# Six products with one adjacency: square blocks in alternating sweeps, each split once for two products

**Profiler page.** One profiled execution on the slowest core, in us unless ns is written; L12 is line 12 of the kernel. 1 busy time (PEld: TensorE's weight loads), 2 busy tenths in 40 slices (PEclk: granted clock), 3 DMA queues, 4 the chain that ended last, 5 costly groups with the idle time before them and its releaser, 6 DMA issues.

```text
span 1222.2 us, 17773 instructions
## 1 busy us (share of the span) xinstructions
PE 1207.1 (99%) x5376; PEld 954.0 (78%) x5376; DVE 1040.0 (85%) x930; ACT 888.2 (73%) x1030; POOL 3.0 (0%) x10
## 2 busy tenths in 40 slices
PE   7999999999999999999999999999999999999997
PEld 5778878787887887787878778778777787877875
DVE  3899998988988998888876878779887989898996
ACT  6877777777777767777867677767677677777774
POOL 0000000000000000000000000000000000000000
PEclk9999999999999999999999999999999999999999
DMA  7799998989999998798888899899988989899994
GB/s 273 268 334 349 359 333 315 339 320 343 344 340 347 343 338 311 259 315 289 295 303 292 316 340 344 315 351 319 323 303 305 311 281 345 296 334 327 353 330 158
DMA packets 106315, 386.92 MB, mean 317 GB/s; under 512 B 11936, under 2 KB 11936, under 8 KB 106272
## 3 DMA queue, kind: packets, MB, share of 16 engines
q1 hardware_dynamic: 104976, 382.25, 87.6%
q0 software_dynamic: 576, 2.10, 0.5%
q10 hardware_dynamic: 720, 2.03, 0.5%
HBM read 384.24 MB, written 2.10 MB: 316 GB/s over the span
## 4 chain that ended last, share of the span: by engine, by line
PE 96%; DVE 1%; DMA 1%; ACT 1%; issue 1%; POOL 0%; DVEq 0%; POOLq 0%; SPq 0%; ACTq 0%
PE acc L659 79%; PE acc L570 8%; PE centered L570 3%; PE g_psum L608 3%; PE centered L592 2%; PE centered L625 1%; PE g_psum L625 1%; DMA raw<-adj_tiles 1%; DVE a_low L541 1%; DMA x<-x_t 0%; ACT scratch L350 0%; PE g_psum L606 0%; DVE scratch L499 0%; DVE g_low L467 0%; ACT a_high L405 0%
## 5 line engine op out<-in xcount | busy, mean ns | idle before, releaser
L541 DVE TENSOR_TENSOR a_low<-raw,a_high 128x1024 fp32r<-128x1024 f32 x720 | 850.4, 1220 | 120.9 <-ACT a_high L405 108.6
L405 ACT ACTIVATE a_high<-raw 128x1024 fp32r<-128x1024 f32 x720 | 758.0, 1063 | 259.8 <-PE acc L659 154.9
L659 PE MATMUL acc<-a_high,g_high 128*128 128x512 f32 x1440 | 477.3, 413 | 1.4 <-DVE a_low L541 0.8
L659 PE MATMUL acc<-a_low,g_high 128*128 128x512 f32 x1440 | 445.1, 390 | 0.0
L659 PE MATMUL acc<-a_high,g_low 128*128 128x512 f32 x1440 | 443.9, 389 | 0.0
L659 PEld LDWEIGHTS acc<-a_high,g_high 128*128 128x128 f32 x1440 | 268.1, 188 | 85.8 <-issue 31.8
L659 PEld LDWEIGHTS acc<-a_high,g_low 128*128 128x128 f32 x1440 | 270.3, 188 | 58.1
L659 PEld LDWEIGHTS acc<-a_low,g_high 128*128 128x128 f32 x1440 | 270.2, 188 | 57.9
L530 DVE TENSOR_TENSOR h<-h,raw 128x1024 f32 (+1 forms) x104 | 126.6, 1217 | 0.0
L570 PE MATMUL acc<-kept,g_whole 128*128 (+1 forms) x192 | 90.1, 591 | 0.0
L570 PEld LDWEIGHTS acc<-kept,g_whole 128*128 128x128 f32 x192 | 36.1, 188 | 28.4 <-issue 25.0
(11 more groups left out here) (57 smaller groups left out, 244.1 us busy)
## 6 DMA issues: line engine op xcount, KB each, us to landing
raw<-adj_tiles SPq DMA_DIRECT2D x720, 512.0 KB, 5.2
kept<-adj_tiles SPq DMA_DIRECT2D x8, 512.0 KB, 6.6
out_t<-x POOLq DMA_DIRECT2D x4, 512.0 KB, 5.1
x<-x_t ACTq DMA_DIRECT2D x3, 512.0 KB, 11.0
x<-x_t SPq DMA_DIRECT2D x1, 512.0 KB, 5.5
w<-weights ACTq DMA_DIRECT2D x1, 448.0 KB, 6.9
b<-biases ACTq DMA_DIRECT2D x1, 2.0 KB, 8.0
```

The lines of the kernel that those rows point to most:

```text
L405: nc.scalar.activation(a_high[:, k % SPLIT_SLOTS, :], raw_tile(j), ACT.Copy).then_inc(high_ready, 1)
L541: nc.vector.tensor_tensor(a_low[:, slot, :], raw_tile(j), a_high[:, slot, :].bitcast(F32), ALU.subtract).then_inc(low_ready, 1)
L659: step = nc.tensor.matmul(y[:, s:s + BANK], g, a[:, slot, s:s + BANK], start=j == 0 and part == 0, stop=False)
```

**Timings so far.**

- median of 3 runs: 1224.17 us
- profiled execution, span: 1222.2 us
- PE (TensorE matmul): 1207.1 us, 99%
- DVE (VectorE): 1040.0 us, 85%
- ACT (ScalarE): 888.2 us, 73%
- POOL (GpSimd): 3.0 us, 0%
- DMA queue of the tiles: 382.25 MB, 87.6% of 16 engines
- chain that ended last: PE 96%, DVE, DMA, ACT and issue 1% each
- mean granted TensorE clock: 0.999

**Reference program.**

```python
h = relu(layernorm(x));  x = x + relu(adj @ (h @ W0) + b0)               # product 0
h = relu(layernorm(x));  h = relu(adj @ (h @ W1) + b1)                   # product 1
x = x + relu(adj @ (h @ W2) + b2)                                        # product 2
h = relu(layernorm(x));  t1 = adj @ h                                    # product 3
t2 = 2 * (adj @ t1) - h                                                  # product 4
x = x + h @ K0 + t1 @ K1 + t2 @ K2 + b3
h = relu(layernorm(x));  x = x + (adj @ h) / rowsum(adj) @ W3            # product 5
```

**Modification.** Adjacency is cut in 64 blocks of 512 x 512 (8 x 8). A sweep goes over the blocks of a product, the next in the opposite order of rows; a block marked `b` is used for product s and at once for product s + 1 (as far as the rows of `g` that it needs are ended), `n` is a use for the next product of a block still held, `m` a use for product s alone. All tiles are streamed; no tile is kept and none multiplied in float32. The product comes first and the weight after it (`post`), so that an epilogue has tokens on partitions: mean and variance by VectorE's `bn_stats` and `bn_aggr`, weight by TensorE, bias and residual by VectorE. Early sums of the next product that have to leave PSUM are saved in `partial`. GpSimd adds the degrees' sums from the raw blocks of the second and third product. The order of each engine's instructions comes from a list schedule computed when the kernel is built, with assumed costs. All loops are unrolled.

```diff
-WHOLE = [15, 31]
-RAW_SLOTS = 6
-SPLIT_SLOTS = 5
+ROWS = 512
+BLOCKS = N // ROWS
+KT = ROWS // P
+RAW_SLOTS = 3
+SPLIT_SLOTS = 4
+ACCS = 6
+BODY = ("m33 {u4}m10 m20 m30 m44 n10 n20 n30 b21 b31 b40 b41 b32 b42 {u5}m55 b50 b43 b51 b52 b53 b54 "
+        "{u6}m66 b60 b61 b62 b63 b64 b65 m77 b70 b71 b72 b73 m74 m75 m76 n74 n75 n76")
+FIRST = " ".join(f"m{r}{c}" for c in range(BLOCKS - 1, -1, -1) for r in range(min(c, 3) + 1))
+SWEEPS = [
+    FIRST + " " + BODY.replace("m33 ", "", 1).format(u4="m47 m46 m45 ", u5="m57 m56 ", u6="m67 "),
+    *["m11 m22 m00 " + BODY.format(u4="", u5="", u6="")] * 4,
+    "m11 m22 m21 m33 m31 m32 m00 m10 m20 m30 " + " ".join(
+        f"m{r}{c}" for r in range(4, BLOCKS) for c in [r, *range(r)]),
+]
...
+SUMMED = {}
+for l, block in enumerate(LOADS):
+    if STEPS[FIRST_STEP[l]][0] in (1, 2):
+        SUMMED.setdefault(block, l)
...
+NORM = [("stats", "DVE", 800, "residual"), ("aggregate", "DVE", 360, "stats"), ("deviation", "ACT", 270, "aggregate"),
+        ("normalize", "DVE", 1120, "deviation"), ("high", "ACT", 620, "normalize"), ("low", "DVE", 630, "high")]
+FRONT = [("evacuate", "ANY", 680, None), ("post", "PE", 900, "evacuate")]
...
+QUARTER, LOAD, HIGH, LOW, SAVE, SUM, DEGREE, LATENCY = 681, 3000, 1920, 2290, 620, 5000, 7200, 150
...
+            def load(l, _):
+                r, c = LOADS[l]
+                if l >= RAW_SLOTS:
+                    sp.wait_ge(low_split, PLACE["DVE"]["split_low", l - RAW_SLOTS, 0])
+                if l - RAW_SLOTS in SUM_AT:
+                    wait_summed(sp, l - RAW_SLOTS)
+                sp.dma_start(raw[:, l % RAW_SLOTS, :], adj_blocks[r * BLOCKS + c]).then_inc(
+                    raw_loaded[l % RAW_SLOTS], 16)
...
+            for _, step, l, _ in ORDER["POOL"]:
+                r, _ = LOADS[l]
+                pool.wait_ge(raw_loaded[l % RAW_SLOTS], 16 * (l // RAW_SLOTS + 1))
+                for k in range(KT):
+                    tile = columns(raw[:, l % RAW_SLOTS, :], k)
+                    count = KT * SUM_AT[l] + k
+                    if r in filled:
+                        pool.wait_ge(tile_summed, count)
+                        nc.gpsimd.tensor_tensor(sums[:, r, :], sums[:, r, :], tile, ALU.add).then_inc(tile_summed, 1)
...
+            def stats_of(p, r):
...
+                for s in range(KT):
+                    step = nc.vector.bn_stats(stats[:, parity(p, r), s, :], subs(columns(x, r))[:, s, :])
...
+            def post(p, r):
+                wait_y(pe, p, r)
+                wait_z_free(pe, "post", p, r)
...
+                for s in range(KT):
+                    step = nc.tensor.matmul(subs(z[:])[:, s, :], subs(y[:, parity(p, r), :])[:, s, :], POST[p],
                                             start=True, stop=True)
...
+            def degree(_, __):
...
+                for tile in range(TILES):
+                    r, s = divmod(tile, KT)
+                    step = nc.tensor.matmul(z[:, tile:tile + 1], sums[:, r, s * P:(s + 1) * P], ones[:],
+                                            start=True, stop=True)
...
+            for i, (p, r, c, l) in enumerate(STEPS):
...
+                for k in range(KT):
+                    while follow and follow[0][0] <= KT * i + k:
+                        _, step, q, row = follow.pop(0)
+                        steps[step](q, row)
+                    high = columns(a_high[:, l % SPLIT_SLOTS, :], k)
+                    low = columns(a_low[:, l % SPLIT_SLOTS, :], k)
+                    g_at = slice((c * KT + k) * P, (c * KT + k + 1) * P)
...
+                    nc.tensor.matmul(out, g_high[p % 2][:, g_at], high, start=first and k == 0, stop=False)
+                    nc.tensor.matmul(out, g_low[p % 2][:, g_at], high, start=False, stop=False)
...
+                    step = nc.tensor.matmul(out, g_high[p % 2][:, g_at], low, start=False,
+                                            stop=last and k == KT - 1)
+                step.then_inc(block_used, 1)
```

More of the change, by code:

```diff
@@ L47 @@
 BIASES = 4
-WHOLE = [15, 31]
-SPLIT = [j for j in range(TILES) if j not in WHOLE]
-RAW_SLOTS = 6
-SPLIT_SLOTS = 5
[L53 to L63, removed]
@@ L66 @@
-START = -1
[L67 to L81, removed]
-}
@@ L96 @@
[L96 to L112, removed]
@@ new lines, in row_at @@
+def row_at(s, i):
+    return i if s % 2 == 0 else BLOCKS - 1 - i
+LOADS = []
+STEPS = []
+for s, tokens in enumerate(SWEEPS):
+    held = {}
+    for token in tokens.split():
+        r, c = (row_at(s, int(d)) for d in token[1:])
+        if token[0] != "n":
+            held[r, c] = len(LOADS)
+            LOADS.append((r, c))
+            STEPS.append((s, r, c, held[r, c]))
+        if token[0] != "m":
+            STEPS.append((s + 1, r, c, held[r, c]))
+assert sorted(t[:3] for t in STEPS) == [
+    (p, r, c) for p in range(PRODUCTS) for r in range(BLOCKS) for c in range(BLOCKS)]
@@ new lines, with sweep_of, group_of @@
+FIRST_STEP = [min(i for i, t in enumerate(STEPS) if t[3] == l) for l in range(len(LOADS))]
+LAST_STEP = [max(i for i, t in enumerate(STEPS) if t[3] == l) for l in range(len(LOADS))]
+assert all(FIRST_STEP[l] > LAST_STEP[l - SPLIT_SLOTS] for l in range(SPLIT_SLOTS, len(LOADS)))
+def sweep_of(i):
+    return SWEEP_AT[i]
+SWEEP_AT = []
+for s, tokens in enumerate(SWEEPS):
+    SWEEP_AT += [s] * sum(2 if t[0] == "b" else 1 for t in tokens.split())
+assert len(SWEEP_AT) == len(STEPS)
+def group_of(i):
+    p, r, _, _ = STEPS[i]
+    early = SWEEP_AT[i] < p
+    turn = p > 0 and r == row_at(p, 0)
+    return p, r, "n" if early and not turn else "m"
@@ new lines @@
+GROUPS = {}
+for i in range(len(STEPS)):
+    GROUPS.setdefault(group_of(i), []).append(i)
+BANK = {}
+BEFORE = {}
+_last = [(-1, None)] * ACCS
+for group in sorted(GROUPS, key=lambda g: GROUPS[g][0]):
+    bank = min(range(ACCS), key=lambda k: _last[k][0])
+    assert _last[bank][0] < GROUPS[group][0]
+    BANK[group], BEFORE[group] = bank, _last[bank][1]
+    _last[bank] = (GROUPS[group][-1], group)
+SUMMED = {}
+for l, block in enumerate(LOADS):
+    if STEPS[FIRST_STEP[l]][0] in (1, 2):
+        SUMMED.setdefault(block, l)
@@ new lines, with engine_orders, work, step_due @@
+QUARTER, LOAD, HIGH, LOW, SAVE, SUM, DEGREE, LATENCY = 681, 3000, 1920, 2290, 620, 5000, 7200, 150
+SHARED = {"z": {"post", "post_kept", "degree"}, "turned": {"transpose"}}
+RELEASE = {"z": {"bias", "add", "divide", "add_kept", "invert"}, "turned": {"keep", "low"}}
+def engine_orders():
+    cost, engine, after, due = {}, {}, {}, {}
+    def work(key, e, ns, before, when):
+        cost[key], engine[key], due[key] = ns, e, when
+        after[key] = {k for k in before if k}
+    def step_due(i):
+        return 4 * QUARTER * i * 1.06
+    first_use, latest = {}, {}
+    for i, (p, _, c, _) in enumerate(STEPS):
+        first_use.setdefault((p, c), i)
+    bank_due = {BEFORE[g]: step_due(GROUPS[g][0]) for g in BANK}
+    for i, (p, r, c, l) in enumerate(STEPS):
+        for k in range(KT):
+            before = {("tile", i, k - 1) if k else ("tile", i - 1, KT - 1) if i else None}
+            if k == 0:
+                if BEFORE[group_of(i)] and GROUPS[group_of(i)][0] == i:
+                    q, row, kind = BEFORE[group_of(i)]
+                    before.add(("save" if kind == "n" else "evacuate", q, row))
+                before |= {("split_low", l, 0), ("low", p - 1, c)}
+            work(("tile", i, k), "PE", QUARTER, before, step_due(i) + k * QUARTER)
+    for l in range(len(LOADS)):
+        when = step_due(FIRST_STEP[l])
+        work(("load", l, 0), "DMA", LOAD, {("load", l - 1, 0) if l else None,
+                                           ("split_low", l - RAW_SLOTS, 0) if l >= RAW_SLOTS else None,
+                                           ("sum", l - RAW_SLOTS, 0)}, when - 9000)
+        work(("split_high", l, 0), "ACT", HIGH, {
+            ("load", l, 0), ("split_high", l - 1, 0) if l else None,
+            ("tile", LAST_STEP[l - SPLIT_SLOTS], KT - 1) if l >= SPLIT_SLOTS else None}, when - 5000)
+        work(("split_low", l, 0), "DVE", LOW, {("split_high", l, 0)}, when - 2500)
+    for n, l in enumerate(SUMS):
+        work(("sum", l, 0), "POOL", SUM, {("load", l, 0), ("sum", SUMS[n - 1], 0) if n else None}, 0)
+    work(("degree", 0, 0), "PE", DEGREE, {("sum", SUMS[-1], 0)}, 0)
+    work(("invert", 0, 0), "DVE", 400, {("degree", 0, 0)}, 0)
+    for p, r in PARTIAL:
+        work(("save", p, r), "ACT", SAVE, {
+            ("tile", GROUPS[p, r, "n"][-1], KT - 1), ("evacuate", p - 1, r) if (p - 1, r) in PARTIAL else None},
+            min(bank_due.get((p, r, "n"), 1e9), step_due(GROUPS[p, r, "n"][-1]) + 15000))
+    for n, (p, r) in enumerate(ENDED):
+        if p == START:
+            work(("x", r, 0), "DMA", 800, {("x", ENDED[n - 1][1], 0) if n else None}, 4000 * n - 20000)
+        names = [f[0] for f in FOLLOW[p]]
+        if p < 5 and (p + 1, r) in first_use:
+            goal = step_due(first_use[p + 1, r])
+        else:
```

(276 more changed lines are left out.)

521 lines of the change are left out of this document (219 added, 302 removed).

**Outcome.** Run time went up by 5.8%.

The kernel takes 1294.66 us (median of 4 runs, 1293.86 to 1295.20) against 1223.72 us before in the same comparison: a ratio of 1.0575, 95% interval 1.056 to 1.059. It is 71 us slower. The profiled execution's span is 1293.2 us.

What follows compares the result with a forecast made beforehand. The prediction took TensorE to bound the kernel nearly throughout: 1116 us of its work, plus 40 us for start, last sweep and waits, plus 10 us at the two ends, about 1165 us, range 1130 to 1210.

Steps and rivals of the forecast that it cites:

- The step that failed: GpSimd's add of a block of sums: 4 x 1.13 = 4.5 us, from its 283 ns operation for 128 columns.
- the step after it: GpSimd's add: slower than TensorE where blocks serve one product, faster than its 5.44 us where they serve two.
- The rival named in the prediction: GpSimd's add at 2.5 times the estimate, 11 us a block, two sweeps 700 us together: about 1490 us; slower 0.10.
- All ways to a slower kernel together: Whole kernel: chance of slower 0.10, beside faster 0.87 and within 0.3% 0.03.
- The sum of TensorE's work: TensorE: products 1045 us, float32 matmuls 56, transposes 8, degree matmuls 7; 1116 us, 91 us less than before.
- 50 us for start, last sweep, epilogues and the two ends: Beside TensorE's work: 20 us start, 5 last sweep, 15 epilogue waits, first norm and raw buffers, 10 two ends.
- A matmul of 512 columns: TensorE's streamed products: 227 ns each, 4608 in all, 1045 us.
- The load volume: Block loads: splitting once for two products cuts them from 382 MB to 244 blocks, 256 MB.
- VectorE's subtracts: VectorE's low halves: from 850 us to about 244 x 2.44 = 595 us.
- 15 us for epilogue waits and raw buffers together: TensorE's waits: 15 us for epilogues, the first norm and GpSimd holding one of three raw buffers.
- 7 us were forecast for them: TensorE's 32 degree matmuls: 7 us.

**Why the prediction was wrong.**

The prediction was 1165 us, faster; the kernel took 1295 us, 71 us more than the kernel before.

**The main cause.** The degrees' sums on GpSimd made the kernel slower: with the adds left out and all else in place it took 1162 us, 132 us less, and the stretch in which they run fell from 503 to 373 us. The adds are slow because VectorE, at work at the same time, keeps them waiting: with VectorE's subtract cut to 128 of 2048 columns and all adds kept, an add fell from 1.84 to 1.34 us and the kernel took 1181 us. A block of sums costs 7.35 us, the 64 of them 470 us, where two sweeps of TensorE's work need 373 us. Each holds one of three raw buffers until it is done, so loads wait (424.8 us of the load queue's time), then the split (ScalarE waits 201.6 us for loads), then TensorE: it is idle for 99 us of the stretch, and its work there takes 31 us longer, at a granted clock of 0.92 instead of 1.00.

**The step that failed** is the estimate of GpSimd's add, 4 x 1.13 = 4.5 us a block, taken from one 283 ns operation of 128 columns with one input at the start of the kernel before, and the step after it, that the sums would therefore keep up with blocks used twice at 5.44 us. Against the add alone the estimate was 0.7 us a block short (1.30 us an add, 5.2 us a block), and that alone would have cost little: at 5.3 us a block, with the subtract cut short, the kernel took 1181 us. What was missing is that the time of an operation on one engine can depend on another engine. The trace of before could not show it, since GpSimd was busy for 3.0 us there. The Trainium skill does: "SBUF — State Buffer", section "Who interferes with whom", says that a VectorE instruction with two inputs in SBUF contends with a GpSimd instruction that reads SBUF, and that the second to start is blocked until the first is done. The trace agrees: an add begun at 336.68 us ended 1.13 us after the subtract that was running, 3.14 us instead of 1.29, and a subtract begun during an add took 2.82 us instead of 2.29.

**The rival named in the prediction** had the right engine and the right stretch: GpSimd at 11 us a block, 1490 us. Its price was too high: 7.35 us, 1.6 times the estimate and not 2.5, was enough. All ways to a slower kernel together had a chance of 0.10. It was written as a matter of GpSimd's own speed, which it mostly is not: alone, an add takes 1.30 us and a block 5.2 us.

**What held.** The sum of TensorE's work, 1116 us, and 50 us for start, last sweep, epilogues and the two ends: without the adds the kernel takes 1162 us, 2.5 us from the forecast. The total is closer than its parts, which is luck: in the profiled execution without the adds TensorE is busy for 1131 us and idle for 36, so two errors of some 15 us cancel. A matmul of 512 columns still takes 0.227 us at full clock (in the timeline of after, high-by-high products start at 299.82 and 300.50 us, three matmuls apart). The load volume was right too: 256 MB of blocks were forecast, and the queue moved 260 MB with `x` and the output. That VectorE's subtracts took 596 us where 595 were forecast is chance: without the adds they take 558 us, 2.29 us a block and not 2.44, and the meeting with GpSimd made up the rest. 15 us for epilogue waits and raw buffers together was the term that should have been 145.

**Idle time is not room.** The same adds on VectorE, with the degree matmuls later, took 0.69 us each without waiting, and the kernel still took 1249 us. VectorE was 63% busy on average while GpSimd did the adds, but a block's subtract and adds follow each other on one engine for 5.1 us, and the epilogue that TensorE waits for (40.7 us for `y`) stands behind them. Orders made for sums on VectorE were not tried.

**The wait for the degrees** is a second, smaller cost. TensorE's order is fixed, and the degree matmuls stood where the schedule thought the sums done. They waited 13 us and ran 14 us, where 7 us were forecast for them. Put into the fourth sweep they gave back 16 us; orders computed with the cost of a sum that was measured, 7.35 us, gave back 17.5 us.

**What to carry to other kernels.**

Work given to an idle engine is priced with its neighbours running: look for operations of VectorE with two inputs in SBUF beside GpSimd operations that read SBUF, and add the wait of both. (One operation with a single tensor input lost too; see below.) When a side job holds a buffer of the main stream, compare its time per buffer with the time the main engine spends on that buffer, in the stretch where both run, not over the whole span. A result that is needed late (here the degrees, for the last product) should stand late in the order of the engine that takes it.

**What was not expected of the hardware.**

Waiting shows as duration. Most of the adds that begin inside a subtract are 3.1 to 3.4 us long in the trace, with no more idle time before them than the others have, so the mean of the group (1.838 us) looks like a slow engine, while its median is 1.295 us. The spread of a group told more than its mean:

```profile
L475 POOL TENSOR_TENSOR sums<-sums,raw x248: 1261/1295/6635, 267.3 to 767.4; 128x512 f32<-128x512 f32 x124
```

VectorE pays for the same meeting: its busy time falls from 816 to 734 us when the adds are left out, and the mean of the normalizing TENSOR_SCALAR from 491 to 343 ns, with the same work. It reads a single tensor, beside two scalars per partition, so two tensor inputs are not needed to lose. An instruction that reads one of its two tensors from PSUM lost nothing: `t`, made from `z` in PSUM and `b` in SBUF, took 686 ns with the adds and 688 without. With the adds:

```profile
L607 DVE TENSOR_SCALAR u<-x,moments,rstd 128x128 f32<-128x128 f32 x128 | 54.8, 491 | 1.6
L565 DVE TENSOR_TENSOR t<-z,b 128x512 f32<-128x512 f32 x24 | 16.5, 686 | 25.2 <-PE z L681 25.2
```

Without them:

```profile
L593 DVE TENSOR_SCALAR u<-x,moments,rstd 128x128 f32<-128x128 f32 x128 | 35.7, 343 | 1.6
L551 DVE TENSOR_TENSOR t<-z,b 128x512 f32<-128x512 f32 x24 | 16.5, 688 | 31.3 <-PE z L667 31.2
```

TensorE's clock fell in the 32 degree matmuls even with no wait before them. With the adds left out the engine was busy all the time, at a granted clock of 1.00 in the 11 us before them and of 0.61 in the 12 us in which they ran, part of that at the lower level (1.2 GHz). Why it fell there is not shown:

```profile
630.00:641.00 11.00, 11.00 (x56) 9.27 (x55) 6.54 (x6) 4.79 (x4) 0.00 (x0) 1.00 0.52 188
641.00:653.00 12.00, 12.00 (x67) 11.92 (x67) 0.13 (x2) 0.00 (x0) 0.00 (x0) 0.61 0.26 89
```

They are one column wide, two records each. At the lower level a record takes 352 ns; that is their mean in the kernel after, at a granted clock of 0.50, and their median without the adds. At full clock it takes about 250 ns: 251 is the median where the same 32 stand in the fourth sweep, at a granted clock of 0.79 in their 10 us (least, median and greatest ns, then start of the first and the last):

```profile
L699 PE MATMUL z<-ones,sums x64: 165/251/353, 956.7 to 965.5; 128*128 128x1 f32 x64
```

In the kernel before they came eight at a time between the products' matmuls and took 245 ns a record on average, with the granted clock at 0.999 over the whole execution.
